# Edge softmax of a graph layer: results gathered before the first nodes of rows are fixed, and the closing index work spread over the loop

**Trace summary.** How to read it: one execution, slowest core, us unless ns; L and a number is a source line. 1 busy time by engine, 2 the same in 40 slices (tenths; PEclk the granted TensorE clock), 3 DMA queues, 4 the chain that set the end, 5 groups by cost and what they waited for, 6 DMA issues and landing times. The chain is left out here.

```text
span 2348.7 us, 38637 instructions
## 1 busy us (share of the span) xinstructions
PE 1789.8 (76%) x11148; PEld 1098.0 (47%) x11148; DVE 1818.6 (77%) x3163; ACT 917.7 (39%) x1931; POOL 1693.7 (72%) x1772
## 2 busy tenths in 40 slices
PE   5568888877777787778887887877777777777377
PEld 5535544444444444444554544444444444444145
DVE  7669998778878777878878777777887877888465
ACT  8124444434434334334434333444433434443121
POOL 0677777777777777777777777777777777777374
PEclk9889999989989989889889889898998999998576
DMA  6798888677767777777677777777777776773354
GB/s 232 233 289 256 271 248 268 210 222 237 229 213 232 230 232 230 228 229 232 215 218 234 220 219 228 232 231 226 230 229 229 231 229 214 235 215 115 109 164 152
DMA packets 380483, 522.46 MB, mean 222 GB/s; under 512 B 68963, under 2 KB 288625, under 8 KB 366962
## 3 DMA queue, kind: packets, MB, share of 16 engines
q1 hardware_dynamic: 288258, 228.18, 32.4%
q10 hardware_dynamic: 35664, 179.21, 21.5%
q0 software_dynamic: 56352, 112.60, 17.4%
HBM read 435.16 MB, written 84.57 MB: 221 GB/s over the span
## 5 line engine op out<-in xcount | busy, mean ns | idle before, releaser
L153 POOL DMA_INDIRECT qsrc<-q_tab,idx_sb x1661 | 1589.7, 957 | 513.6 <-issue 499.9
L829 PE MATMUL qd_ps<-onehot,window 128*128 128x128 f32 x3328 | 526.3, 309 | 138.1 <-DVE onehot L1042 132.7
L935 ACT COPY kq<-qd_ps 128x512 f32<-128x512 f32 x416 | 242.7, 583 | 852.0 <-PE qd_ps L829 831.8
L829 PEld LDWEIGHTS qd_ps<-onehot,window 128*128 128x128 f32 x3328 | 473.3, 219 | 211.7 <-issue 204.2
L1056 DVE TENSOR_TENSOR prod<-qs_ps,kq 128x1024 f32<-128x1024 f32 x416 | 506.2, 1217 | 4.1 <-PE qs_ps L838 2.6
L818 PE MATMUL k_ps<-ea_sb,wk_sb 128*128 128x512 f32 x832 | 492.1, 677 | 12.7 <-DMA ea_sb<-in_ea 12.7
L838 PE MATMUL qs_ps<-ident,qsrc 128*128 128x128 f32 x1664 | 281.4, 296 | 287.1 <-DMA qsrc<-q_tab,idx_sb 285.4
L1052 DVE SCALAR_TENSOR_TENSOR prod<-k_ps,bk_col,kq 128x512 f32<-128x512 f32 x416 | 310.2, 746 | 129.0 <-PE lg_ps L807 117.9
L838 PEld LDWEIGHTS qs_ps<-ident,qsrc 128*128 128x128 f32 x1664 | 203.7, 151 | 369.7 <-issue 359.8
L807 PE MATMUL lg_ps<-prod,heads 128*32 128x384 f32 x3328 | 366.0, 513 | 1.1 <-DVE prod L1056 1.1
L929 ACT ACTIVATE kq<-k_ps,bk_col 128x512 f32<-128x512 f32 x416 | 285.6, 687 | 206.2 <-PE k_ps L818 204.8
(11 more groups left out here) (170 smaller groups left out, 1163.1 us busy)
## 6 DMA issues: line engine op xcount, KB each, us to landing
ea_sb<-in_ea ACTq DMA_DIRECT2D x104, 1024.0 KB
window<-q_tab SPq DMA_DIRECT2D x1664, 64.0 KB
state<-rows ACTq DMA_DIRECT2D x104, 576.0 KB
near_sb<-near_tab SPq DMA_DIRECT2D x104, 512.0 KB
pa_sb<-pa_tab SPq DMA_DIRECT2D x104, 258.0 KB, 8.1
qsrc<-q_tab,idx_sb POOLq DMA_INDIRECT x1661
xs<-in_x SPq DMA_DIRECT2D x15, 448.0 KB, 4.9
q_tab<-qs SPq DMA_DIRECT2D x14, 448.0 KB, 2.5
```

The source lines that it names most:

```text
L153: pool.indirect_dma_start(out=qsrc[0:n, r, j, :], out_offset=None, in_=q_tab, in_offset=bass.IndirectOffsetOnAxis(ap=idx_sb[0:n, u // QUAD ...
L829: t = nc.tensor.matmul(qd_ps[:, at], window[:, r, j, :], onehot[:, m % 2, at], start=True, stop=True)
L935: nc.scalar.copy(kq[:, m % 2, 1, :], qd_ps[:, :]).then_inc(qd_copied, 1)
```

**Old kernel.**

- time, median of 3 runs: 2353.46 us (2349.38 to 2354.01)
- the profiled execution's own time: 2350.5 us
- its span, first to last instruction: 2348.7 us
- POOL busy: 1693.7 us, 72%
- DVE busy: 1818.6 us, 77%
- PE busy: 1789.8 us, 76%
- gathers of sources / of results: 1661 / 98

**Computes.**

```python
h = relu(layernorm(x))
q, v = h @ Wq.T + bq, h @ Wv.T + bv             # N x 8 x 16
k = edge_attr @ Wk.T + bk                       # E x 8 x 16
qs, qd = q[src], q[dst]
in_m, out_m, diag_m = (qs*k).sum(-1), (qd*k).sum(-1), (qs*qd).sum(-1)
score = (softmax_by(in_m/4, dst) + softmax_by(out_m/4, dst)
         + softmax_by(diag_m/4, dst)) * distance**lam
out = x + leaky_relu(segment_sum(score[..., None] * v[dst], dst) @ Wo.T + bo, 0.1)
```

**Modification.**

1. **No write-back.** POOL no longer writes the fixed rows into `state`; right after its gather for `fix` it gathers the results. The fix is brought to the nodes in another way: for each row, `nf` (new, `ends_of_rows` in the node pass) holds row and column of its first node in the node tables and whether the node ends in this row. `spread_fix` makes the score of the fixed first node and lays it, with a one as ninth value, at its column (128 x 882); two matmuls with the one-hot `at_fix` sum this to the node's row; `take_fix` copies the scores out (`fix_add`) and blanks `has` where a fix stands (`has_own`). In the out pass one more DVE operation for each step adds `fix_add`.
2. **Marks.** Twelve more units (32 to 43) make two marks, so all 104 are made by unit 87.
3. **Words.** `total_marks` and `take_totals` move to unit 88; words are opened, cleaned, scanned and counted in thirds (128 x 528) in units 89 to 94, and the steps of `place` follow in units 95 to 97, all inside the loop.
4. **Last unit.** `sums_ready` is also given after the first of the last unit's two sum scans; PE transposes them to two places (`turn_last`); DVE copies the second (`take_last_rows`) while ACT copies the first, and ACT stores without its copy to `held`.
5. `ends_rows` is loaded in two parts; the transposes of `pens` are done earlier; `ends` and its neighbours lie over `prod` instead of `window`. `dst_i` has one column more (the first destination of the next row).

The core of the diff:

```diff
+TWICE = (0, 8, 9, 10)
+NMU = NM - QUAD * len(TWICE)
+PARTS = 3
+def marks_of(u):
+    return (0, 1) if u // QUAD in TWICE else (u % 2,)
...
-            pool.wait_ge(fixed_ready, 1)
-            pool.indirect_dma_start(out=state, out_offset=bass.IndirectOffsetOnAxis(ap=fix_i[:, 0:1], axis=0),
-                                    in_=fixed[:, :, :].rearrange("p k c -> p (k c)"), in_offset=None
-                                    ).then_inc(fix_out, 16)
             pool.wait_ge(edge_step, 20)
-            pool.wait_ge(fix_out, 16)
             pool.sem_inc(pool_turns, 1)
...
+            def turn_last(k, turned):
+                pe.wait_ge(sums_ready, NCOL - 1 + k)
+                pe.wait_ge(rows_ready, 3 * (NCOL - 1) + 1)
+                for a in range(A):
+                    t = nc.tensor.transpose(turned[:, a * P:(a + 1) * P], sums[:, 1, k, a, 1:W1], ident[:, :])
+                t.then_inc(sums_turned, 1)
...
-            for k in range(3):
-                turn_sums(NCOL - 1, 1, k)
+            turn_sums(NCOL - 1, 1, 0)
...
+            turn_last(1, t_ps)
+            turn_last(2, qs_ps[:, 1, :])
...
+            pe.wait_ge(fix_step, 5)
+            for ps, k, n in ((lg_sum, 0, QUAD), (max_sum, QUAD, H + 1 - QUAD)):
+                t = nc.tensor.matmul(ps[:, 0:n * NT], at_fix[:, :],
+                                     fix_wide[:, k:k + n, :].rearrange("p k t -> p (k t)"), start=True, stop=True)
+            t.then_inc(fix_summed, 1)
...
-            finish_unit(NCOL - 1, 1)
+            store(NCOL - 1, 1)
...
+                    for c in range(PARTS):
+                        if (k, g) == (1 + 2 * c, 1):
+                            open_words(c)
+                        if (k, g) == (1 + 2 * c, 3):
+                            clean_words(c)
+                        if (k, g) == (2 + 2 * c, 1):
+                            count_runs(c)
+                        if (k, g) == (2 + 2 * c, 3):
+                            count_inside(c)
...
+                dve.wait_ge(step[3], k + 1)
+                nc.vector.tensor_tensor(score_m[:, b, 0:n, :], score_m[:, b, 0:n, :], fix_add[:, bass.ds(at, n), :],
+                                        ALU.add).then_inc(step[4], 1)
```

More of the change, by code:

```diff
@@ L78, in tiles_before, with marks_before @@
     return sum(gathered(k // NG, k % NG, j) > 0 for k in range(n % QRING, n + 1, QRING) for j in range(GRP))
+def marks_of(u):
+    return (0, 1) if u // QUAD in TWICE else (u % 2,)
+def marks_before(u):
+    return sum(len(marks_of(k)) for k in range(u))
 def need(eng, sem, n):
@@ new lines, in count_runs @@
+            def count_runs(c):
+                n = nodes_of(c)
+                dve.wait_ge(word_step, 13 + 5 * c)
+                nc.vector.tensor_tensor_scan(by_node(runs)[:, n, :].rearrange("p n k -> p (n k)"),
+                                             inside[:, n, :].rearrange("p n k -> p (n k)"),
+                                             by_node(bits)[:, n, :].rearrange("p n k -> p (n k)"), 0.0,
+                                             ALU.mult, ALU.add).then_inc(word_step, 1)
@@ L1255, in join_fix @@
                 dve.wait_ge(join_step, 8)
-                nc.vector.tensor_copy(fixed[:, 0, :], best[:, :])
-                nc.vector.tensor_tensor(fixed[:, 1:3, :], part[:, :, 0, :], part[:, :, 1, :], ALU.add
-                                        ).then_inc(fixed_ready, 1)
-            def place():
-                dve.wait_ge(word_step, 17)
+                nc.vector.tensor_tensor(fixed[:, :, :], part[:, :, 0, :], part[:, :, 1, :], ALU.add
+                                        ).then_inc(fix_step, 1)
@@ L1263, in place, with tile_of_edge @@
+            at, low, tile, row, over, four, left, sofar = (edge_f[:, k, :] for k in range(8))
+            e_i, low_i, row_i, four_i = (edge_i[:, k, :] for k in range(4))
+            def tile_of_edge():
+                dve.wait_ge(word_step, 12 + 5 * PARTS)
                 nc.vector.tensor_tensor(has[:, :], last_f[:, 1:NN], last_f[:, 0:NT], ALU.is_gt)
-                at, low, tile, row, over, four, left, sofar = (edge_f[:, k, :] for k in range(8))
-                e_i, low_i, row_i, four_i = (edge_i[:, k, :] for k in range(4))
@@ L1369, in out_pass @@
         pool_turns = env["pool_turns"]
-        step = [sem(f"node_step{i}") for i in range(4)]
+        step = [sem(f"node_step{i}") for i in range(5)]
         hv_ready = sem("hv_ready")
@@ L1463, in _ @@
             env["edges_done"](act)
+            env["fix_done"](act)
             copy(0, 0)
```

245 lines of the change are left out of this document (168 added, 77 removed).

**Effect.** Faster: a run takes 0.83% less time than it did.

The changed kernel takes 2331.43 us (median, 2328.75 to 2331.72), the kernel before 2351.42 us (2347.22 to 2354.01) on the same chip, four runs each: ratio 0.9917 [0.99, 0.9935], 20.0 us less. The forecast was 2332, with 2324 to 2341. The profiled execution took 2331.17 us with a span of 2329.3, where 2327.3 was forecast, so the sum was 2.0 us too low. That is less than its terms were off.

A forecast was written before the change was run, and what follows sets the result against it. POOL's gathers were taken to bound loop and out pass. Gains of 11.8 (write-back), 5.2 (lag), 3.8 (stream) and 1.4 (last unit), less 0.8, gave 21.4 us: profiled 2350.5 to 2329.1, median near 2332, range 2324 to 2341.

The forecast's parts named there:

- What bounds the kernel: Whole kernel: POOL's gathers, one in 1.25 us, set the loop and out pass; the program's end is one chain.
- the signs named for being right: New profile: POOL's end near 2165, no gather over 2.2 us, sum over heads 5 us later, store 8.5 after that.
- Write-back gone: Before the out pass: first result gather 1.25 us behind the fix's gather instead of 13.0, gain 11.8 us.
- The cover: Start of out pass: DVE's first step about 4 us late costs nothing, as POOL waits only before its 29th gather.
- POOL's stream: Source gathers in the loop: words in thirds hold them about 2.0 us instead of 5.8, gain 3.8, bounds 0 and 5.8.
- The lag: Loop's end: last sum over heads 4.9 us behind POOL's end instead of 10.1, gain 5.2 us.
- The last unit: From the last sum over heads to the store: part of the work goes beside the second scan, gain 1.4 us.
- Marks: Twelve loop units get one more mark, under 1 us of DVE each, hidden in 4 us idle: no effect.
- The out pass: First result gather to the end: 143.0 us plus 0.8 for the added DVE operations and held gathers.
- the clock at the end: Rival, out pass's last steps: full PE clock saves 3.1 us in each of two steps, 2326; otherwise 2334.
- The sum: Profiled execution: first result gather at 2183.5, end at 2327.3; 21.4 us less, 2350.5 to 2329.1.
- The rival "slower": Loading the wider `dst_i` delays x behind it; 22 us late loses all gains, 30 us gives 2361; chance 0.04.

The follow-up runs named there:

- The second pair of profiles: No edit: the kernel before and the changed kernel each profiled once more; 2342.86 and 2324.73 us, ratio 0.9929.
- the first pair: No edit: the first profiles of the kernel before and of the changed kernel; spans 2348.7 and 2329.3 us.
- the last experiment: Changed kernel with marks made by four one-operand operations and, in the last unit, fourth group's pick and keys before third group's transposes; 2321.84 us, 0.9916 of the kernel before.

**Why the prediction was right, and where its terms were not.**

**What bounds the kernel.** Right. POOL's pitch sets the loop, and the end is one chain. The second pair of profiles adds up to the whole difference over exactly that chain. Of the signs named for being right, POOL's end (2164.7 in that pair), the longest gather held by words (1.92 us, under 2.2), the store, the first result gather and the waits of DVE's steps came as said; the sum over heads did not.

**Write-back gone: 11.8 predicted, 11.75 measured**, and 13.1 when put back. DVE starts its first step 15.6 us behind the fix's gather (predicted 15 to 17), and the next steps wait for results again. The cover held, and less of it was needed than was worked out. The first step's results were taken to land 11.1 us behind the fix's gather. In the three traces that hold their landings (whole words, marks with one operand, two operands added) they land 14.2 to 14.6 us behind it, so DVE is late by about 1 us, not by 4. Why the seventh result gather lands 5.5 to 5.8 us after its start there is open.

**POOL's stream: 3.8 predicted, 3.0 measured** in the pair at equal gather times, 3.3 for the thirds alone. The words' held time went from 5.8 us to 2.4 and 2.3, where about 2.0 was worked out (three scans at 0.45 and nine short operations at 0.1 make 2.25). In the first pair 3 ns more in each of 1661 gathers, some 4 us in all, swallowed it; the same 947 ns came and went in other executions of other kernels, and the changed kernel had both, so it belongs to the execution.

Forty added two-operand products held gathers for 36.6 us, forty reductions for none, forty one-operand products for 17.1. The Trainium skill, SBUF — State Buffer, "Who interferes with whom", infers that a two-operand operation would not hold the building of descriptors: the first run contradicts that for an indirect DMA, which also reads its row numbers (`idx_sb`) from SBUF. No run here has a DMA without them. The Trainium skill also says in that section that a `tensor_reduce` on trn2 does not contend and that a `tensor_scalar` can: the other two agree.

**The lag: 4.9 predicted; 6.8 measured in both profiles of the changed kernel, 5.2 in three others with the same order.** This term was mis-sized, in the step "the last transposes then wait for the landing, 1.35 us behind POOL's end". They start 4.0 us behind it, or 2.4 in those three; what follows, 2.8 us, is as predicted (2.9). In no profile does PE idle just before them. They stand in PE's order behind what follows the third group's: a sum over heads, the last pick, the last keys, another sum and a turn, which took 6.1 us at a mean granted clock of 0.72 and 4.5 at 1.00. And the third group's own transposes start only 3.8 to 4.0 us after that group's last gather, in eleven executions, after a wait for just these DMAs; the 2.3 us that were assumed for a landing are those of the fix's gather. From the third group's last gather to POOL's end are 5.95 us, so the last transposes come 3.9 + 6.1 - 5.95 = 4.0 us behind it, or 3.9 + 4.5 - 5.95 = 2.4.

So of the 1.9 us that the term missed, 1.6 are the clock. The prediction gave 4.4 us at full clock and 5.4 at half, for the work behind the last transposes; measured are 5.2 and 6.8, since the half clock fell on the pick and the keys ahead of them, which were not in the sum. That the forecast of 4.9 lies near the 5.2 is in part luck. Why the third group's sources take 3.9 us is not shown; those of the last group, with no gather behind them, were used 2.7 us after their gather's start in the last experiment.

The half that concerned DVE is shown in part. Before, PE's pick for the third group waited 4.1 us (3.8 in the other profile) for DVE's mask, which stands behind the counting of unit 102:

```profile
2166.28 2.02 PE L829 MATMUL qd_ps<-onehot,window 128*128 128x128 f32 x8 [4.11 <-DVE onehot L1042]
```

The third group's transposes then started 7.4 and 6.5 us after its last gather. In the changed kernel PE waits for sources there and not for DVE, and 3.4 and 2.25 us of lag were gained instead of 5.2. With the words late and only the write-back gone the wait for the mask was 1.5 us, the transposes came at 3.9 and the lag was 7.3, which makes the move of the words worth 2.1 us at equal clock. Why the kernel before was later still is open in part: the pick above and the keys behind it ran at half clock there (2.0 and 1.8 us, against 1.1 and 1.0 in the kernel with only the write-back gone).

**The last unit: 1.4 predicted, 1.45 measured**, and undone again when the part was. From the store to the fix's gather 3.5 us instead of 4.0, which was not in the sum. Of that 0.4 go with the last unit too: with the row ends loaded in two parts but the last unit as before it was 3.8 and 3.9.

**Marks: nothing.** They hold 28 gathers before and 31 after, and 16 to 38 over all kernels that make them with two operands; no run separates the twelve added ones.

**The out pass: 143.8 predicted, 139.25 measured.** Here the rival "the clock at the end" came in by half: the bias matmuls of one step still took 3.35 us, those of a later one 1.34. Over all executions this stretch is 138.0 to 140.0 us where the last 20 us have a granted clock of 0.67 or more, and 142.2 to 143.3 where it is 0.50 to 0.59, for the kernel before (143.0 and 138.3) as for the others. So it was no effect of the change that can be told from chance.

**The sum.** The first result gather stood at 2190.1 instead of 2183.5: 5.3 from the stream, 1.9 from the lag, less 0.5 from the fix's gather and 0.05 from the store. The out pass was 4.6 shorter. The 2.0 us by which the sum missed is what these leave of each other, so the time was met better than its terms. At equal gather times the whole gain of the spans was 19.3 us, against 21.4 predicted: 0.8 missing in the stream, 2.95 in the lag; 0.5 more from the fix's gather; and the out pass 0.3 shorter instead of 0.8 longer.

**The rival "slower".** `dst_i` with its odd rows landed in 8.0 us, as before:

```profile
dst_i<-in_dst_ext SPq DMA_DIRECT2D x1, 840.5 KB, 8.0
```

**What to carry to other kernels.**

A round trip through memory on the engine that bounds the next stage is paid in full even if it moves only 36 KB (128 rows of 72 float32): fix the few rows beside the bulk transfer, and check how much later the consumer may start. When a bound engine builds DMAs, look at which operations its neighbour runs while it does: their kind and their length count, not the neighbour's load. One profile of a variant can feign or hide several us, so compare like with like: the lag of an experiment only with a lag at the same granted clock, the stream only after its held time is counted. When a chain at the end is costed, follow each engine's program order back one group further than the last instruction, and take a landing time from the stage with that stage's traffic.

**What the runs showed of the hardware.**

- A VectorE operation with two operands in SBUF holds a GpSimd indirect DMA that begins inside it. Beside the 40 added products of 1.82 us, gathers that began 0.04 us or more behind the operation's start ended 0.82 us (up to 0.85) behind its end; those already being built when it began, 23, and nine that began in its first 0.03 us were not held. It cost 0.92 us for each operation.
- A one-operand fp32 product of 128 x 1584 in place (1.01 us) held also the gathers already being built: those begun up to 0.48 us ahead of it ended 0.12 us behind its end, and those begun inside it 0.81 us behind (0.12 where they began in its first 0.03 us). It cost 0.43 us for each; a `tensor_reduce` of 1.80 us held none.
- 416 one-operand operations of 128 x 99 with bf16 out (0.35 us each) held two gathers in all, for 0.15 us.
- When one source of holds was taken away, another held more: the marks' 7.2 us went, `terms` took 4.7 more in one profile and 2.9 in the other with the same marks. The terms of such a sum are not independent.
- The same stretch of PE's matmuls took 4.5 us at a granted clock of 1.00 and 6.1 at a mean of 0.72, in executions of kernels that do not differ there.
- The time of one indirect gather of 128 rows is 944 ns in eleven profiles and 947 in three, one of them of the changed kernel, which is 4 us over 1661.
